# Residual row sums made in two earlier stages instead of the last one, and norms laid out by token tile

## The diff under test

1. The dense stage computes, on VectorE, `x + xn * root + bfc + out_b` of each tile and stores it (`x_sums`). The load of tile i+2 of `x` now waits for the sum of tile i, as both use the same buffer.
2. In the second attention layer VectorE adds these rows to the product with Wfc, where ScalarE copied the product; SyncE loads them.
3. The tail reads one array instead of two; ScalarE's scaling and GpSimd's two additions go.
4. The norms of a group are laid out with one group of 32 PSUM partitions for each tile (128 columns) where it was one for each block of heads (512 columns). `measure` issues 16 products of 128 columns for 4 of 512, and VectorE's addition, reciprocal and rounding work on 128 columns for 512. They now run in one go, ahead of the copy of the gates.

```diff
     # tiles_in, dense stage
+        def sums(i, it, p):
+            e.wait_ge(s_out[p], it * 16 + 16)
+            e.wait_ge(S["xn_ready"], i + 3)
+            c.link(e.scalar_tensor_tensor(sx[:, p, :], xn[:, :], sq[:, 1:2], xb[:, p, :], ALU.mult, ALU.add))
+            e.tensor_tensor(sx[:, p, :], sx[:, p, :], bias[:, 0, :], ALU.add).then_inc(S["sum_ready"], 1)
...
             if ahead:
+                sums(i + 1, it if p == 0 else it + 1, 1 - p)
                 low(i + 1, 1 - p)
...
     # gat_items, second layer, ScalarE
-                else:
-                    e.wait_ge(S["h0_done"], i + 3)
-                    e.wait_ge(h_out[p], it * 16 + 16)
-                    e.activation(ho[:, p, :], (psh0, psh1)[p][:, :], ACT.Copy).then_inc(S["h0_taken"], 1)
...
     # gat_items, VectorE
+        def summed(i, it, p):
+
+            e.wait_ge(S["h0_done"], i + 2)
+            e.wait_ge(h_out[p], it * 16 + 16)
+            e.wait_ge(sums_in[p], it * 16 + 16)
+            e.tensor_tensor(ho[:, p, :], (psh0, psh1)[p][:, :], sx[:, p, :], ALU.add).then_inc(S["h0_taken"], 1)
...
                 prepare(i + 2, it + 1, p)
                 base = [base[1] if p else base_of(e, i + 1), base_of(e, i + 2)]
+                if not first:
+                    summed(i, it, 1 - p)
                 softmax_exponents(i + 2, it + 1, p, base[1])
                 combine(i + 1, 1 - p, base[0])
...
     # tail_weights, GpSimd
-        for r in (0, 2):
-            c.link(e.affine_select(out=by_head, in_=by_head, compare_op=ALU.not_equal, fill=1.0, base=-r,
-                                   pattern=[[-32, KD], [-1, 2], [0, 64]], channel_multiplier=1))
+        for j in range(GT):
+            for r in (0, 8):
+                c.link(e.affine_select(out=by_head, in_=by_head, compare_op=ALU.not_equal, fill=1.0, base=-32 * j - r,
+                                       pattern=[[-2, KD], [-1, 2], [0, 64]], channel_multiplier=1))
...
     # tail_groups, GpSimd
-                wait_apart(e, y_in, u * 16 + 16, apart)
-                for j in range(GT):
-                    wait_apart(e, S["sum_a"], u * GT + j + 1, apart)
-                    e.tensor_tensor(xb[:, j, :], xb[:, j, :], yb[:, j, :], ALU.add).then_inc(S["sum_b"], 1)
-                    e.wait_ge(S["sum_b"], u * GT + j + 1)
-                    e.tensor_tensor(xb[:, j, :], xb[:, j, :], T["bias"][:, :], ALU.add).then_inc(S["sum_ready"], 1)
...
     # tail_groups, ScalarE
-        def rows(u, js):
-            wait_apart(e, x_in, u * 16 + 16, S["act_apart_t"])
-            wait_apart(e, x_in2, u * 16 + 16, S["act_apart_t"])
-            for j in js:
-                e.activation(xb[:, j, :], xb[:, j, :], ACT.Identity, bias=T["xc"][:, bass.ds(u * GT + j, 1)],
-                             scale=T["xs"][:, bass.ds(u * GT + j, 1)]).then_inc(S["sum_a"], 1)
...
     # tail_groups, VectorE
-        def norms_taken(r):
+        def norms(r):
             e.wait_ge(S["m_done"], r + 1)
-            e.tensor_scalar(rn[:, :], psc[:, :], 1e-8, None, ALU.add).then_inc(S["m_taken"], 1)
-
-        def norms_inverted(r):
+            e.tensor_scalar(rn[:, :], psc[:, 0:P], 1e-8, None, ALU.add).then_inc(S["m_taken"], 1)
             e.wait_ge(S["m_taken"], r + 1)
             cr.link(e.reciprocal(rn[:, :], rn[:, :]))
-
-        def norms_parts(r):
-
             cr.link(e.tensor_copy(rh[:, :], rn[:, :]))
-            e.scalar_tensor_tensor(rs[:, :], rh[:, :].bitcast(f32), T["part"][:, 0:1], rn[:, :], ALU.mult, ALU.add)\
-             .then_inc(S["rs_ready"], 1)
+            for j in range(GT):
+                rows = slice(32 * j, 32 * j + 32)
+                e.scalar_tensor_tensor(rs[rows, j * P:(j + 1) * P], rh[rows, :].bitcast(f32), T["part"][rows, 0:1], rn[rows, :],
+                                       ALU.mult, ALU.add).then_inc(S["rs_ready"], 1)
...
             if a:
-                norms_taken(r)
+                norms(r)
...
             if b:
                 summed(u, 1 - p, 1)
-            if a:
-                norms_inverted(r)
...
-            if a:
-                norms_parts(r)
             if c:
                 for j in range(GT):
                     result(g, p, j)
...
     # tail_groups, TensorE, measure
             for k in range(KD):
                 e.wait_ge(S["q_ready"], r * KD + k + 1 + KD)
-                last = e.matmul(psc[32 * k:32 * k + 32, :], T["ks"][:, k, :], qf[:, k, :], start=True, stop=True)
+                for j in range(GT):
+                    last = e.matmul(psc[32 * j:32 * j + 32, 0:P], T["ks"][:, k, :], qf[:, k, j * P:(j + 1) * P],
+                                    start=(k == 0), stop=(k == KD - 1))
             last.then_inc(S["m_done"], 1)
```

More of the change, by code:

```diff
@@ L113, in build @@
     xtt = nc.dram_tensor("x_norm_t_parts", (NPAD, 2 * D), f32)
+    xst = nc.dram_tensor("x_sums", (NPAD, D), f32)
     slots = nc.dram_tensor("slot_table", (NITEMS * SLOTS, 1), i32)
@@ L133, in build @@
         K["incl"] = ksb("incl", [P, P])
-        dram = dict(h1t=h1t, h2t=h2t, yt=yt, slots=slots, xtt=xtt)
+        dram = dict(h1t=h1t, h2t=h2t, yt=yt, slots=slots, xtt=xtt, xst=xst)
         with ExitStack() as st:
@@ L143, in build @@
                 edges(nc, K, pre, src, dst, dram)
-                dense_in(nc, K, pre, wq, x, qkv_b, gamma, beta, dram)
+                dense_in(nc, K, pre, wq, x, qkv_b, gamma, beta, bfc, out_b, dram)
             gat(nc, K, 1, b1, W2, as2, ad2, dram["h1t"], dram["h2t"], dram)
             gat(nc, K, 2, b2, Wfc, None, None, dram["h2t"], dram["yt"], dram)
-            tail(nc, K, wq, x, bfc, out_w, out_b, Wr, br, fW1, fb1, fW2, fb2, out, dram)
+            tail(nc, K, wq, out_w, Wr, br, fW1, fb1, fW2, fb2, out, dram)
 def edges(nc, K, pre, src, dst, dram):
@@ L349, in _, with dense_in @@
             last.then_inc(items_row, 1)
-def dense_in(nc, K, pre, wq, x, qkv_b, gamma, beta, dram):
+def dense_in(nc, K, pre, wq, x, qkv_b, gamma, beta, bfc, out_b, dram):
     with ExitStack() as st:
@@ L465, in _, with tiles_in @@
         c.link(e.tensor_tensor(K["bq"][:, :], qb[:, :], psq[:, :], ALU.add))
-def tiles_in(nc, K, st, w1, wkv, bkv, x, dram):
+def tiles_in(nc, K, st, w1, wkv, bkv, x, bfc, out_b, dram):
     def sb(name, shape, dt=f32):
@@ L488, in tiles_in @@
     one = sb("one_column", [P, 1])
+    sx = sb("x_sum", [P, 2, D])
+    bias = sb("last_biases", [P, 2, D])
     gt = sb("x_by_k", [P, KD, D])
@@ L501, in tiles_in @@
              "k_done k_taken kexp_ready kf_ready kp_hi kp_lo xp_hi xp_lo g_done k_summed zeros_ready g_taken mixed kv_taken "
-             "a_dve bn_seen slot_free slot_copied").split()
+             "a_dve bn_seen slot_free slot_copied sum_ready").split()
     S = {n: sem(n) for n in names}
+    s_out = [sem("s_out0"), sem("s_out1")]
+    bias_in = sem("last_biases_in")
     slotdma = [sem(f"slot_dma{i}") for i in range(2)]
@@ L510, in _, with keep_sum @@
     def _(e):
-        with e.Fori(0, TRIPS) as t:
+        def keep_sum(i, p):
+            e.dma_start(dram["xst"].ap()[bass.ds(i * P, P), :], sx[:, p, :]).then_inc(s_out[p], 16)
+        for p in range(2):
+            e.dma_start(xb[:, p, :], x[p * P:(p + 1) * P, :]).then_inc(x_in[p], 16)
+        for j, b in enumerate((bfc, out_b)):
+            e.dma_start(bias[:, j, :], b.rearrange("(o c) -> o c", o=1).to_broadcast([P, D])).then_inc(bias_in, 16)
+        with e.Fori(0, TRIPS - 1) as t:
             it = e.snap(t)
@@ L514, in _ @@
                 i = it * 2 + p
-                e.wait_ge(S["xn_ready"], i + 1)
-                e.dma_start(xb[:, p, :], x[bass.ds(i * P, P), :]).then_inc(x_in[p], 16)
-        e.wait_ge(S["xn_ready"], NT)
+                e.wait_ge(S["sum_ready"], i + 1)
+                e.dma_start(xb[:, p, :], x[bass.ds((i + 2) * P, P), :]).then_inc(x_in[p], 16)
+                keep_sum(i, p)
+        e.wait_ge(S["sum_ready"], NT - 2)
         e.dma_start(xb[0:LAST, 0, :], x[(NT - 1) * P:N, :]).then_inc(x_in[0], 16)
+        keep_sum(NT - 3, 0)
+        for i, p in ((NT - 2, 1), (NT - 1, 0)):
+            e.wait_ge(S["sum_ready"], i + 1)
+            keep_sum(i, p)
         e.wait_ge(x_in[0], 16 * (TRIPS + 1))
+        e.wait_ge(s_out[0], 16 * (TRIPS + 2))
+        e.wait_ge(s_out[1], 16 * (TRIPS + 1))
     @block.gpsimd
@@ L666, in _ @@
         low(0, 0)
+        for p in range(2):
+            e.sem_inc(s_out[p], 16)
+        e.wait_ge(bias_in, 32)
+        c.link(e.tensor_tensor(bias[:, 0, :], bias[:, 0, :], bias[:, 1, :], ALU.add))
+        sums(0, 0, 0)
         low_rows(0, 0)
@@ L753, in _ @@
         last.then_inc(S["mixed"], 1)
-A_STEPS = 14
-A_START = 9
+A_STEPS = 16
+A_START = 11
 def gat(nc, K, layer, bias, W, att_s, att_d, table, result, dram):
@@ L769, in gat @@
             gat_weights(nc, K, prep, layer, w, bcol, bias, W, att_s, att_d, dram)
-        gat_items(nc, K, st, layer, w, bcol, table, result)
+        gat_items(nc, K, st, layer, w, bcol, table, result, dram["xst"])
```

(69 more changed lines are left out.)

38 lines of the change are left out of this document (12 added, 26 removed).

## What the kernel has to compute

```python
xn = layernorm(x)
h = relu(gat_conv(xn, edges, W1, a_src1, a_dst1, b1))        # 4 heads of 256
h = relu(gat_conv(h, edges, W2, a_src2, a_dst2, b2))
gnn = h @ Wfc + bfc                                          # 512 columns
m = layernorm(xn) * gamma + beta
q, k, v = elu(m @ Wq) + 1, elu(m @ Wk) + 1, m @ Wv           # 8 heads of 64, with biases
o = (q @ (k.T @ v)) / (q . sum(k) + 1e-8)                    # by head: the normalizer is one number per row and head
mix = o @ out_w.T + out_b + xn
x = x + gnn + mix
x = x + moe(layernorm(x))                                    # softmax router, top 2, capacity 3125
```

## The kernel as it stood

| | |
|---|---|
| time, median of 3 | 4101.18 us (4099.27 to 4102.04) |
| profiled execution, its own time | 4102.41 us |
| its span in the profile | 4100.8 us |
| PE (TensorE) busy | 3756.8 us, 92% |
| DVE (VectorE) busy | 2520.2 us, 61% |
| ACT (ScalarE) busy | 2113.2 us, 52% |
| POOL (GpSimd) busy | 1188.9 us, 29% |
| granted TensorE clock, mean | 0.967 |
| from 100 to 1150 us (dense stage): PE busy, clock | 974.94 us, 0.97 |
| from 2080 to 2920 us (second layer): PE busy, clock | 778.32 us, 0.98 |
| from 3080 to 4080 us (tail): PE busy, clock | 917.20 us, 0.95 |

### One profiled run, no edit

One profiled execution on the slowest core, in us unless ns is written; L12 is line 12 of the kernel. 1 busy time (PEld: TensorE's weight loads), 2 busy tenths in 40 slices (PEclk: granted clock), 3 DMA queues, 4 the chain that ended last, 5 costly groups with the idle time before them and its releaser, 6 DMA issues. The chain is left out here.

```text
span 4100.8 us, 77112 instructions
## 1 busy us (share of the span) xinstructions
PE 3756.8 (92%) x20508; PEld 3133.7 (76%) x20508; DVE 2520.2 (61%) x7400; ACT 2113.2 (52%) x5215; POOL 1188.9 (29%) x1524
## 2 busy tenths in 40 slices
PE   3699999999849999999999699999996999999997
PEld 1599999999739999999999666666664677777775
DVE  9644454445475555555555477777774767777675
ACT  0466666666424444444454366666662444444442
POOL 0333330000132222222222233333332444444442
PEclk9899999999869999999999899999997999999998
DMA  1133332323312222222222233333334333333331
GB/s 63 57 106 116 114 116 106 116 113 116 114 46 86 85 85 86 86 85 86 86 86 85 87 99 101 102 102 102 100 97 134 103 113 108 127 102 115 110 103 39
DMA packets 224349, 398.12 MB, mean 97 GB/s; under 512 B 32794, under 2 KB 114842, under 8 KB 224314
## 3 DMA queue, kind: packets, MB, share of 16 engines
q1 hardware_dynamic: 177306, 271.66, 19.6%
q10 hardware_dynamic: 25184, 84.56, 5.2%
q0 software_dynamic: 21824, 41.50, 3.4%
HBM read 253.23 MB, written 167.66 MB: 103 GB/s over the span
## 5 line engine op out<-in xcount | busy, mean ns | idle before, releaser
L1257 PE MATMUL ps_h<-w_next,features_t_parts 128*128 128x346 f32 (+2 forms) x7680 | 1545.6, 347 | 0.0
L1257 PEld LDWEIGHTS ps_h<-w_next,features_t_parts 128*128 128x128 f32 x7680 | 1238.2, 189 | 109.8 <-issue 53.0
L1008 POOL TENSOR_TENSOR features_t_parts<-features_t,features_t_parts 128x512 fp32r<-128x512 f32 x160 | 203.2, 1270 | 1103.1 <-ACT features_t_parts L1073 1103.1
L1066 ACT ACTIVATE features_t<-ps_t,bias_c 128x128 f32<-128x128 f32 x1296 | 370.6, 369 | 281.6 <-PE ps_t L1251 274.8
L707 PE MATMUL ps_h<-w,x_norm_t 128*128 128x346 f32 x2844 | 466.2, 321 | 1.6 <-DVE x_norm_t L628 1.6
L707 PEld LDWEIGHTS ps_h<-w,x_norm_t 128*128 128x128 f32 x2844 | 457.8, 189 | 8.4 <-issue 1.9
L1052 ACT ACTIVATE weights_steep<-ps_b,exponent_shifts 128x64 f32<-128x64 f32 x656 | 215.6, 329 | 460.8 <-DVE exponents L1158 460.8
L1145 DVE TENSOR_REDUCE edge_max<-ps_b 128x4 f32<-128x256 f32 x164 | 69.7, 425 | 462.1 <-PE ps_b L1227 462.1
L1183 DVE SCALAR_TENSOR_TENSOR state<-state,base_scale,ps_a 128x256 f32<-128x256 f32 x648 | 267.4, 474 | 2.5 <-PE ps_a L1243 2.4
L1902 PE MATMUL ps_rot<-g_xn_t,wq 128*128 128x512 f32 x960 | 251.0, 413 | 11.9 <-DMA g_xn_t<-x_norm_t_parts 11.9
L628 DVE TENSOR_TENSOR x_norm_t<-ps_h,x_norm_t 128x512 fp32r<-128x512 f32 x79 | 54.7, 692 | 307.7 <-ACT x_norm_t L559 307.7
(11 more groups left out here) (354 smaller groups left out, 6355.2 us busy)
## 6 DMA issues: line engine op xcount, KB each, us to landing
state<-h_table SPq DMA_DIRECT2D x166, 520.0 KB, 3.5
h_table<-next_rows SPq DMA_DIRECT2D x80, 520.0 KB, 2.7
h_table<-h_rows ACTq DMA_DIRECT2D x79, 520.0 KB, 2.7
g_xn_t<-x_norm_t_parts SPq DMA_DIRECT2D x80, 512.0 KB, 5.7
x_norm_t_parts<-x_norm_t ACTq DMA_DIRECT2D x79, 512.0 KB, 3.4
gnn_out<-next_rows SPq DMA_DIRECT2D x80, 256.0 KB, 2.0
x_rows<-in_x_dram SPq DMA_DIRECT2D x78, 256.0 KB, 2.6
g_x_sum<-in_x_dram SPq DMA_DIRECT2D x39, 512.0 KB, 3.8
```

The source lines that it names most:

```text
L1008: e.tensor_tensor(ft[:, p, 1, D:HC], ff[:, 1, :], ft[:, p, 0, D:HC].bitcast(f32), ALU.subtract).then_inc(S["second_ready"], 1)
L1066: last = e.activation(ff[:, j, b * P:(b + 1) * P], pst[:, b * P:(b + 1) * P], ACT.Relu, bias=bcol[:, 4 * j + b:4 * j + b + 1])
L1257: last = e.matmul(out, ft[:, p, a, k * P:(k + 1) * P], w[:, b, k, c0:c1], start=(k == 0 and n == 0), stop=(k == KH - 1 and n == 2))
```

## Measured

Faster: a run takes 1.8% less time than it did.

The changed kernel takes 4025.21 us (median of 4, 4022.0 to 4029.28) where the kernel before, on the same chip, took 4100.23 us (4098.26 to 4102.04). The ratio is 0.9818, 95% interval 0.9803 to 0.9832: 75 us less.

The account below looks back on a forecast made before the run. TensorE was taken to bound every stage. Waits 30, pacing 16, clock 8 and pipeline ends 3 gave 57 us off; less 4 for issues and 4 for the second layer, 49 off: 4052 us, between 4028 and 4082.

Parts of the forecast that it names:

- The late results: Tail, before the products that spread the norms: VectorE's 3.35 us reciprocal falls to 0.85, 2.5 us less in each of 20 rounds.
- 30 us of waits: Tail, TensorE before the spread products (L1927): of 33 us of waits that should vanish, perhaps 30 are saved.
- 16 us of pacing: Tail, four spread products (L1927): unpaced by VectorE, 1.2 us a round for 2.0, 16 us off in all.
- The small operations beside GpSimd: Tail: VectorE is late also because small operations such as L1854 take 1.16 us while GpSimd adds rows; no separate size.
- The norm products: Tail, L1920: 16 products stream the same columns as 4; more issues may cost 0.2 us a round, 4 us in all.
- The second layer: Second layer: VectorE's added 0.69 us just fits its 0.85 us wait; 0.05 us may leak over 82 items, costing 4 us.
- The clock: Tail: granted clock is only 0.95 and should rise a little with no gap in each round, about 8 us off.
- The dense stage: Dense stage: VectorE waits 3.9 us a tile before L628, so two more operations of 0.7 to 1.2 us cost nothing.
- the tail's ends: Tail: filling and draining the pipeline gives 3 us more off.

## Afterwards

### Why the direction was right and the size too small

**The main cause.** The change is 75 us faster because TensorE, which bounds the kernel, lost two waits in every round of the tail (64 us in all) and part of a third in every second item of the second layer (10 us net). The two waits of the tail have different causes: VectorE delivered the results at the end of a round late, behind its work on the norms, and it made the last query features late, behind router operations that GpSimd's and ScalarE's row sums held up. Each half of the change takes one away. With the norms by tile alone the kernel took 4054.2 us, with the row sums moved alone 4054.3 us, with both 4025.2 us, for 4100 us before. The two parts save 45.6 and 45.5 us by themselves and 75 together. The rest, 16 us, is about what both take from the same waits: with the features late the new norms already cut the norm products by 0.63 us a round, and either half alone ends the clock losses of 0.4 us a round (18 rounds of each: 11 and 7 us).

**The late results: about the right size, half of it from the reciprocal.** The prediction said that a 3.35 us reciprocal on VectorE makes its results late, so that TensorE idles before the products that spread the norms and is paced in them; it gave this 30 us of waits and 16 us of pacing. A quarter of the columns did bring the reciprocal to 0.95 us, the wait before those products fell from 37.1 to 6.0 us, and in a round at full clock the last phase with its gap went from 7.88 to 6.54 us and the spread products from 2.04 to 1.29 us: 24 and 13.5 us over 18 rounds. With one 512-column reciprocal, of which nothing is read, put back into the changed kernel, 26.7 us came back. The time saved on VectorE is not the gain: that reciprocal of 3.35 us is worth 1.1 us a round there, because VectorE waits 0.9 us between results when it is early. So the reciprocal explains only half of the 2.1 us a round that these two phases lost. For the other half the rounding and the splitting of the norms stand ready as a cause (0.42 and 1.13 us of VectorE, right ahead of the results before, earlier in the round now), but no run moves them alone. The small operations beside GpSimd, the prediction's other reason, had little part in it: with the row sums moved alone the last phase went from 7.88 to 7.67 us only.

The prediction also took all 33 us of waits for something of every round. The norm parts ended two of them, while the pipeline filled:

```profile
PE ps_rot L1927 <- DVE g_out L1770: 21.7, 18, 1.6
...
PE ps_rot L1927 <- DVE g_norm_parts L1753: 11.2, 2, 5.7
```

In the changed kernel one such wait of 3.3 us is left; what that saved belongs to the 5.5 us that the tail gained at its ends.

**The norm products: the step that failed.** The prediction counted only their columns, found them unchanged, and added 0.2 us a round for more issues, 4 us in all. They took 2.48 us a round before and 1.01 us after: 27 us less, a miss of 31 us. The columns cost what they did (1.00 us in the old layout and 1.01 us in the new one, once both are fed in time). Before, they waited inside their 2.48 us for the last query features. Those come from VectorE behind the router's small operations, four of which took 0.6 to 1.2 us on average for 0.19 us while GpSimd added rows, and ScalarE's row scalings delayed the router by another 0.7 us. The router's operation of 1.16 us, which the prediction quoted as a reason for the late results, was part of the cause; its consequence was looked for in the results at the end of the round, where VectorE had waited for TensorE in between (26.8 us over 17 rounds, before the router's counts) and the delay was already gone. Without GpSimd's additions, and with the rest of the kernel with the norms by tile alone as it was, 14.6 us went. With the additions put back into the changed kernel, without ScalarE's part, nothing changed (4026.9 us): 3.1 us of delay just fits before the norm products, 3.9 us does not. So with the new layout the wait needed both engines' work. In the old layout neither was taken away by itself. The rows of these operations before:

```profile
L1851 DVE CAST r_index_f<-r_index 128x32 f32<-128x32 uint32 x20 | 22.7, 1134 | 0.7
...
L1840 DVE TENSOR_TENSOR r_probs<-r_exp,r_small 128x32 f32<-128x32 f32 x20 | 17.8, 891 | 0.7
...
L1836 DVE TENSOR_TENSOR r_logits<-r_logits,r_small 128x32 f32<-128x32 f32 x20 | 11.9, 593 | 0.7
```

**The trap in the row.** The norm products' idle time was given as 2.1 us, so the wait could not be seen there. It stood in their weight loads, which sat idle 19.8 us until the features came (27.6 us in all), and in a busy time of 44.4 us for work that takes 22 us. That a group is busy does not mean that it moves. The weight loads before, and in the changed kernel:

```profile
L1920 PEld LDWEIGHTS ps_counts<-g_q,ksum_by_head 128*32 128x32 f32 x160 | 8.1, 108 | 27.6 <-DVE g_q L1740 19.8 <-issue 7.3
```

```profile
L1946 PEld LDWEIGHTS ps_counts<-g_q,ksum_by_head 128*32 128x32 f32 x640 | 16.1, 109 | 10.4 <-issue 7.4 <-DVE g_q L1771 3.1
```

**The second layer: wrong sign.** The prediction expected the added 0.69 us to fit VectorE's wait for the spread logits, with 4 us leaking. It gave the removal of ScalarE's copy no value, and the exchange of the two brought 10 us. The copy of 0.61 us stood ahead of ScalarE's conversion of the second half, which releases GpSimd's subtraction of 1.27 us; VectorE's chain to the next state does not go on until that subtraction ends. Without the copy GpSimd starts 0.5 us sooner. With ScalarE's copy put back, and no addition, the kernel took 4036.2 us. With the addition done beside ScalarE's copy the layer took 774.9 us, 1.3 us more than without it, because VectorE has to wait for GpSimd there anyway. In the changed kernel the addition fits in every second item only. There the item takes 8.65 us for 9.16; in the others the addition starts 0.7 us later, VectorE's own work ends 0.6 us behind GpSimd's, and the item takes 9.35 us for 9.12. TensorE's waits for the state, over the layer, before and after:

```profile
PE ps_t L1251 <- DVE state L1183: 36.8, 78, 1.9
```

```profile
PE ps_t L1315 <- DVE state L1243: 27.6, 41, 1.9
```

The relief without the addition was not run. If every item then took 8.65 us, the layer would be some 28 us shorter still: an estimate, from 0.70 us in 41 items.

The Trainium skill, page "SBUF — State Buffer", section "Who interferes with whom", says that a VectorE instruction with two SBUF inputs contends with a GpSimd instruction that reads SBUF, that a copy or cast in a two-port mode contends with GpSimd too, and that there the one that comes second blocks for the whole instruction. The traces agree with it: the additions and the cast on 32 columns were stretched to 0.6 to 1.3 us and a copy of 4 columns to 0.95 us, while an operation with one input in PSUM stayed at 0.69 us beside GpSimd's, and a reduction of 32 columns at 0.19 us.

**A cost not seen.** The norms now run in one go ahead of the copy of the gates, 3.0 us of VectorE for 0.68 us there. TensorE's spreading of the gates and its last two mixed products take 6.69 us for 6.08 us: 11 us lost. In one round of the changed kernel the spreading starts 0.15 us after the copy of the gates, and the mixed products behind it 0.05 us after VectorE has taken the mixed rows out of a bank: both come behind the norms on VectorE. The loss shows in every kernel with the new norms, row sums moved or not, and not in the one with the row sums moved and the old norms.

**The clock.** The forecast gave 8 us. In 8 of the 18 rounds before, the granted clock was under 1.00 in the 4 us from the spread products on: 0.50 in the first of them, after a gap of 5.7 us, and 0.64 to 0.81 in seven, after gaps of 1.0 to 1.6 us. The ten others had gaps of 1.0 to 1.3 us and kept 1.00. After, it is 1.00 in all. The mean round was 46.39 us before and a round at full clock 46.01 us, so 7 us. The dense stage was forecast unchanged and is.

**The sum.** By the traces: results 24, pacing 13.5, norm products 27, clock 7, the tail's ends 5.5 and its weights 1, less 11 for the gates, is 67 for 65 measured; the second layer adds 10.4, and 0.7 is lost before it. The prediction had 57 for the tail with its ends, less 4 for the norm products and 4 for the second layer.

### What to carry to other kernels

Look at the weight loads beside the products: a wait inside a group of matmuls stands there, and a busy time above what the same columns take elsewhere is a wait too. When work leaves GpSimd or ScalarE, list the operations that it slowed or stood ahead of, and follow each to the next place where TensorE waits; the value is found there and not in the time of the work removed. A delay that meets a wait further on is worth nothing, so read each row's lateness at the point of use, in rounds at full clock.

### What the runs showed of the hardware

- Eight records of the norm products in the old layout (four blocks of 512 columns, each to its own 32 PSUM partitions, 605 ns a record) took 1.06 us when their inputs were there, and 32 records of 128 columns 1.08 us. The Trainium skill, page "TensorE: Matmul & The Clock Gate", Part 3, says that products to distinct groups of 32 output partitions run side by side; the trace agrees.
- A reciprocal took 3353 ns on 128x512 and 953 ns on 128x128, where an addition on 128x512 took 0.69 us.
- Gaps of TensorE of 1.0 to 1.6 us once a round were followed in seven rounds by a stretch with a granted clock of 0.50; in ten rounds, with gaps of 1.0 to 1.3 us, they were not. Here is one of the seven, in the kernel before (columns: the stretch, its length, PE busy, clock, DMA share, GB/s). The kernel with the sums moved alone, with gaps of 0.9 to 1.1 us, showed 1.00 in the 4 us from the spread products on in each of its last 18 rounds.

```profile
3602.00:3604.00 2.00, 1.38 (x3) 0.91 0.11 39
3604.00:3606.00 2.00, 2.00 (x9) 0.50 0.00 0
3606.00:3608.00 2.00, 2.00 (x9) 0.74 0.94 387
3608.00:3610.00 2.00, 2.00 (x13) 1.00 0.34 137
```
